# Graph convolution with residual and layer norm: a new order for the first batch and a new end

**Profiler page.** The page is one execution under the profiler, slowest core; times in us unless marked ns, Lnnn a source line. Parts: engine busy times, 40 slices in busy tenths (PEclk is TensorE's granted clock), DMA queues, the critical chain, the costliest instruction groups (busy, mean ns, idle before and its releaser), DMA issues.

```text
span 233.6 us, 3900 instructions; the slowest of 8 cores (231.4 to 233.6 us)
## 1 busy us (share of the span) xinstructions
PE 219.3 (94%) x1079; PEld 183.7 (79%) x1079; DVE 175.8 (75%) x375; ACT 111.9 (48%) x188; POOL 24.5 (10%) x42
## 2 busy tenths in 40 slices
PE   6799899899997999999999999999999999999970
PEld 6786688688786888888888888888888888888860
DVE  4465899993999699984975589976776579757883
ACT  2476989420324689622232888621133797502211
POOL 1000000000101330001021230001022230001222
PEclk9999999999999999999999999999999999999996
DMA  4899210500000002800500004000000004000013
GB/s 98 291 264 317 70 45 0 164 18 1 0 3 0 0 1 74 332 1 3 176 5 0 0 3 181 1 3 0 0 0 0 4 1 180 1 3 0 0 65 116
DMA packets 6181, 14.15 MB, mean 61 GB/s; under 512 B 528, under 2 KB 528, under 8 KB 5776
## 3 DMA queue, kind: packets, MB, share of 16 engines
q1 hardware_dynamic: 6160, 13.91, 18.2%
HBM read 9.71 MB, written 4.19 MB: 60 GB/s over the span
## 4 chain that ended last, share of the span: by engine, by line
PE 68%; DVE 11%; issue 6%; DMA 6%; ACT 3%; SPq 2%; POOL 1%; DVEq 1%; POOLq 0%; ACTq 0%
PE p_main L341 9%; PE p_main L345 9%; PE p_main L340 9%; PE p_main L467 8%; PE p_main L469 8%; PE p_main L468 8%; DMA x_sb<-w2t 6%; PE p_at L332 4%; ACT yh L638 2%; PE p_stat L467 2%; PE p_stat L469 2%; PE p_stat L468 2%; DVE resid L824 1%; PE p_agg L426 1%; DVE w2l L717 1%
## 5 line engine op out<-in xcount | busy, mean ns | idle before, releaser
L340 PE MATMUL p_main<-ath,w1h 128*128 128x512 f32 x128 | 50.5, 395 | 1.3 <-ACT rr L572 1.3
L341 PE MATMUL p_main<-ath,w1l 128*128 128x512 f32 x128 | 49.9, 390 | 0.0
L345 PE MATMUL p_main<-atl,w1h 128*128 128x512 f32 x128 | 49.3, 390 | 0.0
L467 PE MATMUL p_main<-w2h,rh 128*128 128x512 f32 x96 | 38.6, 402 | 0.0
L469 PE MATMUL p_main<-w2h,rl 128*128 128x512 f32 x96 | 37.5, 391 | 0.0
L468 PE MATMUL p_main<-w2l,rh 128*128 128x512 f32 x96 | 37.4, 390 | 0.0
L901 DVE TENSOR_TENSOR rl<-rr,rh 128x512 fp32r<-128x512 f32 x32 | 22.1, 689 | 12.6 <-ACT rr L572 12.5
L340 PEld LDWEIGHTS p_main<-ath,w1h 128*128 128x128 f32 x128 | 24.0, 188 | 6.8 <-issue 1.7
L345 PEld LDWEIGHTS p_main<-atl,w1h 128*128 128x128 f32 x128 | 24.0, 188 | 5.4 <-issue 0.3
L341 PEld LDWEIGHTS p_main<-ath,w1l 128*128 128x128 f32 x128 | 24.0, 188 | 4.8
L638 ACT ACTIVATE yh<-centred,small 128x512 fp32r<-128x512 f32 x15 | 10.8, 722 | 33.4 <-POOL small L1009 17.7
(11 more groups left out here) (123 smaller groups left out, 352.9 us busy)
## 6 DMA issues: line engine op xcount, KB each, us to landing
x_sb<-x SPq DMA_DIRECT2D x3, 1024.0 KB, 6.9
out<-t_sb SPq DMA_DIRECT2D x3, 1024.0 KB, 4.7
adjt_sb<-adjt SPq DMA_DIRECT2D x4, 256.0 KB, 4.5
x_sb<-x SPq DMA_DIRECT2D x2, 512.0 KB, 7.0
resid<-w1t SPq DMA_DIRECT2D x2, 512.0 KB, 10.9
x_sb<-w2t SPq DMA_DIRECT2D x1, 1024.0 KB, 14.2
t_sb<-w2t SPq DMA_DIRECT2D x1, 1024.0 KB, 9.5
out<-t_sb SPq DMA_DIRECT2D x4, 256.0 KB, 2.5
```

The lines of the kernel that those rows point to most:

```text
L340: pe.matmul(p_main[ht % MAIN][:], w1h[:, dt, cols], ath[:, dt], start=dt == 0, stop=False)
L341: pe.matmul(p_main[ht % MAIN][:], w1l[:, dt, cols], ath[:, dt], start=False, stop=False)
L345: last = pe.matmul(p_main[ht % MAIN][:], w1h[:, dt, cols], atl[:, dt], start=False, stop=dt == DT - 1)
L467: pe.matmul(acc, rh[:, ht, rows], w2h[:, ht, piece.cols], start=ht == 0, stop=False)
```

**Starting point.**

- median of 3 runs: 236.06 us (235.3 to 262.49)
- the profiled execution, its own time: 235.12 us
- its span, slowest core: 233.6 us
- TensorE (PE) busy, 1079 matmuls: 219.3 us, 94% of the span
- VectorE (DVE) busy: 175.8 us, 75%
- ScalarE (ACT) busy: 111.9 us, 48%
- granted TensorE clock, 8 cores: 0.989 to 0.996

**Computes.**

```python
H = (adj != 0); w = adj[:, 0, :]
Dn = 1 / einsum('nce,ne->nc', H, w); Be = 1 / H.sum(axis=1)      # 0 where the sum is 0
def conv(v, W, b):
    m = Be[:, :, None] * einsum('nce,nch->neh', H, v @ W.T)
    return Dn[:, :, None] * einsum('nce,neh->nch', H, m) + b
h = relu(conv(x, W1, b1))                      # 512 -> 1024
h = (h - mean(h)) * rsqrt(var(h) + 1e-5) * gamma + beta
y = conv(h, W2, b2) + x                        # 1024 -> 512
out = layer_norm(x + y)                        # no gain and no bias
```

**Change tried.** In the first batch ScalarE splits no w2 tile ahead of the relus; both engines split them at other places of the loop. VectorE multiplies three beta tiles ahead of the loop and adds the hidden tiles 5 to 7, with the squares of 4 to 6, behind it; beta, the first residual and the split of beta's sum move ahead of the first norm, other residuals behind it. TensorE makes the next transposes later, the statistics and the second aggregations earlier. In the last batch the second graph is aggregated in a bank of p_main, the last graph is split into 320 and 192 columns instead of 256 and 256, VectorE's steps have another order, and the last scaling becomes a subtraction and a product, the product shared by VectorE (320 columns) and ScalarE (192), each part with a store of its own. Declarations of semaphores are left out.

```diff
...
+        T_AT, FOLD_AT, BETA_AT, Y_AT, EARLY_BETA = (0, 5), (1, 3), (2, 2), ((2, 5), (3, 3)), 3
+        LATE_ADD = 5
+        LAST_CUT = 320
+        SCALE_CUT = 320
         BE_STEPS, D_STEPS, VAR1_STEPS, SUM_STEPS = 3, 9, 6, HT - 1
@@ -201,12 +208,13 @@
             found = []
             for g in range(GB):
                 if b == NB - 1 and g == GB - 1:
-                    for half, agg_acc in enumerate((p_prep, p_stat)):
-                        cols = slice(half * DI // 2, (half + 1) * DI // 2)
-                        found.append(Piece(GB * b + g + half, g, cols, True, p_at[half], agg_acc))
+                    for part, agg_acc in enumerate((p_prep, p_stat)):
+                        cols = (slice(0, LAST_CUT), slice(LAST_CUT, DI))[part]
+                        found.append(Piece(GB * b + g + part, g, cols, True, p_at[part], agg_acc))
                 else:
                     y_acc = p_main[(HT + g) % MAIN] if g < MAIN else p_stat
-                    found.append(Piece(GB * b + g, g, slice(0, DI), False, y_acc, p_agg))
+                    agg_acc = p_main[HT % MAIN] if b == NB - 1 and g == 1 else p_agg
+                    found.append(Piece(GB * b + g, g, slice(0, DI), False, y_acc, agg_acc))
             return found
         def x_loads(b):
@@ -281,10 +289,12 @@
                 if g < GB - 1:
                     sp.wait_ge(norm_ready, GB * (NB - 1) + g + 1)
+                    sp.dma_start(out[NB - 1, :, g], t_sb[:, g]).then_inc(stored, 16)
                 else:
-                    sp.wait_ge(end_ready, 1)
-                sp.dma_start(out[NB - 1, :, g], t_sb[:, g]).then_inc(stored, 16)
+                    sp.wait_ge(end_ready, 2)
+                    sp.dma_start(out[NB - 1, :, g, :SCALE_CUT], t_sb[:, g, :SCALE_CUT]).then_inc(stored, 16)
             sp.wait_ge(stored, 16 * (NB - 1 + GB))
+            sp.wait_ge(end_stored, 16)
         @block.tensor
@@ -410,9 +420,12 @@
                   .then_inc(stats_done, 1)
             def aggregate_y(b, piece):
-                if piece.agg_acc is p_agg and piece.n > 0:
-                    pe.wait_ge(t_ready, piece.n)
+                if b == NB - 1 and piece.g == 1:
+                    pe.wait_ge(centred_ready, piece.n)
+                elif piece.agg_acc is p_agg and piece.n > 0:
+                    pe.wait_ge(t_ready, piece.n - 1 if b == NB - 1 and piece.g == 2 else piece.n)
                 acc = piece.agg_acc[:, piece.cols]
                 of_y = piece.n % 2
                 if piece.halved:
@@ -432,16 +445,16 @@
             def between_terms(b, i, ht, first, last_batch):
                 of_batch = pieces(b)
-                if i == 0 and ht == (3 if first else 1) and not last_batch:
+                if (i, ht) == (T_AT if first else (0, 1)) and not last_batch:
                     transpose_operator(b + 1)
-                if (i, ht) == (1, 6 if first else 2):
+                if (i, ht) == (FOLD_AT if first else (1, 2)):
                     statistics(b, last_batch)
-                if (i, ht) == (2, 5) and first:
+                if (i, ht) == BETA_AT and first:
                     weight_beta()
-                if (i, ht) == ((3, 2) if first else (2, 4 if last_batch else 3)):
+                if (i, ht) == (Y_AT[0] if first else (2, 4 if last_batch else 3)):
                     aggregate_y(b, of_batch[0])
-                if (i, ht) == (3, 6) and first:
+                if (i, ht) == Y_AT[1] and first:
                     aggregate_y(b, of_batch[1])
                 if i == GB and ht == 2:
@@ -595,9 +608,8 @@
             split_at(0, 3)
             split_w1(3)
             act.wait_ge(consts_loaded, 16)
-            split_w2(0)
-            split_w2(1)
-            split_w2(2)
+            split_w2_after = {1: (0, 1), 2: (2,), 3: (3,), 4: (4,), 5: (5,), 6: (6, 7)}
             def body(b, first, last_batch):
                 for ht in range(HT):
@@ -612,8 +624,9 @@
                         scale_edges(b + 1)
                     if ht == 6 and not last_batch:
                         scale_last_graphs(b + 1)
-                    if first and ht < HT - 3:
-                        split_w2(ht + 3)
+                    if first:
+                        for of_w2 in split_w2_after.get(ht, ()):
+                            split_w2(of_w2)
                 if not last_batch:
                     copy_gt(b + 1)
                 if first:
@@ -641,6 +654,13 @@
                         last_norm(b, i - 2)
             batches(body)
+            g = GB - 1
+            act.wait_ge(rstd2_ready, GB * NB)
+            act.wait_ge(end_ready, 1)
+            act.activation(t_sb[:, g, SCALE_CUT:], resid[:, g, SCALE_CUT:], ACT.Copy, scale=rstd2[:, g:g + 1])\
+               .then_inc(last_part_ready, 1)
+            act.wait_ge(last_part_ready, 1)
+            act.dma_start(out[NB - 1, :, g, SCALE_CUT:], t_sb[:, g, SCALE_CUT:]).then_inc(end_stored, 16)
         @block.vector
@@ -886,13 +906,14 @@
             split_at(0, 3)
             split_w1(3)
             dve.wait_ge(consts_loaded, 16)
-            split_w2_after = {0: (0, 1), 1: (2, 3), 3: (4,), 4: (5,), 6: (6, 7)}
+            for ht in range(EARLY_BETA):
+                add_beta(ht)
+            split_w2_after = {1: (0, 1), 2: (2,), 3: (3,), 4: (4,), 5: (5,), 6: (6,), 7: (7,)}
             residual_after = (3, 4)
-            beta_after = (0, 1, 3, 4)
             def body(b, first, last_batch):
                 of_batch = pieces(b)
@@ -900,9 +921,10 @@
                     dve.wait_ge(r_ready, HT * b + ht + 1)
                     dve.tensor_tensor(rl[:, ht], rr[:, ht % RS], rh[:, ht].bitcast(F32), ALU.subtract)\
                        .then_inc(rl_ready, 1)
-                    add_tile(b, ht)
-                    if ht > 1:
-                        add_square(b, ht - 1)
+                    if not first or ht < LATE_ADD:
+                        add_tile(b, ht)
+                        if ht > 1:
+                            add_square(b, ht - 1)
                     if ht == 1 and not first:
                         before = pieces(b - 1)[-1]
                         add_residual(b - 1, before)
@@ -912,8 +934,9 @@
                     if first:
                         for of_w2 in split_w2_after.get(ht, ()):
                             split_w2(of_w2)
-                        if ht in beta_after:
-                            add_beta(beta_after.index(ht))
+                        if ht == 4:
+                            for of_w2 in range(EARLY_BETA, HT // 2):
+                                add_beta(of_w2)
                     if ht == 2 and not last_batch:
                         edge_scales(b + 1)
                     if ht == 3:
@@ -922,23 +945,23 @@
                         scale_operator(b + 1)
                     if ht in residual_after and not first:
                         residual(b, residual_after.index(ht))
+                if first:
+                    for ht in range(LATE_ADD, HT):
+                        add_tile(b, ht)
+                        add_square(b, ht - 1)
                 sum_blocks(b, 0)
                 add_square(b, HT - 1)
                 sum_blocks(b, 1)
                 if first:
-                    add_beta(4)
-                    add_beta(5)
+                    for ht in range(HT // 2, HT):
+                        add_beta(ht)
+                    residual(b, 0)
+                    split_sum()
                 else:
                     residual(b, 2)
                 first_norm(b)
-                if first:
-                    add_beta(6)
-                    add_beta(7)
-                    residual(b, 0)
-                    split_sum()
-                    residual(b, 1)
                 centre(b, of_batch[0])
-                residual(b, 2 if first else 3)
+                residual(b, 1 if first else 3)
                 for i, piece in enumerate(of_batch[:GB - 1] if last_batch else of_batch):
                     if i > 1:
                         graph_statistics(of_batch[i - 2])
@@ -947,14 +970,19 @@
                     if i > 1:
                         graph_variance(b, i - 2)
                     split_y(piece)
-                    add_beta_term(b, i)
-                    if first and i == 1:
-                        residual(b, GB - 1)
+                    if not last_batch:
+                        add_beta_term(b, i)
+                    elif i < 2:
+                        add_beta_term(b, 2 * i)
+                        add_beta_term(b, 2 * i + 1)
+                    if first and i < 2:
+                        residual(b, i + 2)
                     if last_batch and i == 1:
                         shift_last()
                     if i > 0:
                         add_residual(b, of_batch[i - 1])
-                        piece_statistics(of_batch[i - 1])
+                        if not last_batch or i < 2:
+                            piece_statistics(of_batch[i - 1])
```

(24 more changed lines are left out.)

**Effect.** Change in run time: -1.3%.

The changed kernel takes 232.78 us, median of 4 runs (232.15 to 233.42), against 235.68 us before. The ratio is 0.9867 with a 95% interval of 0.9843 to 0.989: 1.3% faster, by the ratio some 3.1 us, about 1 us short of the forecast sum.

A forecast was written before the change was run, and what follows sets the result against it. TensorE was taken to bound the kernel, busy 219.3 of 233.6 us; its idle time in the first batch (3.2 us) and the end (0.9 us) sum to 4.1 us, 236.06 to 232.0 us, range 230.2 to 235.0.

The forecast's parts named there:

- forecast sum: First batch 3.2 us plus end 0.9 us: 4.1 us in all, from 236.06 to 232.0 us.
- First batch, 3.2 us forecast: TensorE's three first-batch waits of 1.4, 1.3 and 0.8 us go; 3.2 of the 3.5 us counted as won.
- The first wait: First batch: TensorE's 1.3 us wait for rr goes, as ScalarE splits no w2 tiles ahead of the first relu.
- the other two: First batch: TensorE's waits for t_sb, 1.4 us, and g_sb, 0.8 us, go through VectorE's and TensorE's new order.
- g_sb came 3.6 us earlier: First batch: g_sb some 3 us earlier and its reader two steps later, so the 0.8 us wait goes.
- the first centring: First batch, VectorE: centring some 4 us earlier, outweighing the earlier second aggregation; the 1.4 us wait for t_sb goes.
- The rival, late w2 splits that starve the first projection: w2 splits behind the loop's last tiles starve the first projection for 5 us: 237 us; slower given 0.06.
- The end, 0.9 us forecast: Last batch: earlier normalisation 0.4 us, shared scaling 0.2 us, narrower last part 0.3 us; together 0.9 us.
- The last part normalised 0.4 us earlier: Behind the last projection: VectorE, busy with statistics, normalised it late; about 0.4 us comes back.
- The last scaling shared, 0.2 us: End of the last batch: the last scaling, 0.55 us over 512 columns, is shared, winning 0.2 us.
- A narrower last part, 0.3 us: Last graph: the narrower last part shortens three steps on the path by an estimated 0.3 us in all.
- The freed bank, forecast to remove little: Last batch: the freed bank removes little; no size was given.

**Why the prediction was right about the gain and wrong about the end.**

**Main cause.** The kernel became faster because TensorE, which sets its time, no longer waits in the first batch: its idle time between 23 and 75 us fell from 3.6 to 0.2 us. With the first batch's new order alone the kernel took 232.03 us against 235.33 us, ratio 0.987, the ratio of the whole change (0.9867). With the new end alone it took 235.71 us, ratio 1.0015.

**First batch, 3.2 us forecast: right.** The order alone gave 3.3 us between the medians, 3.1 us by the ratio. TensorE had waited three times in the first batch: for the first relu, for the operand g_sb of the next transposes, and for the addition (t_sb) that empties the bank of the second aggregation. The first wait is separate from the other two, as assumed. It (forecast to go, 1.3 us, its size on the slowest core) came from ScalarE, which split three w2 tiles ahead of the relu and waited up to 2.1 us for the load of w2 before it could. With these splits put back on ScalarE alone the wait returned, 1.5 us on the core where ScalarE waited 2.05 us for the load and none where it waited 0.25 us, while the other two waits stayed away; that kernel's ratio was 0.9904, which overlaps the change's. The forecast named the splits and not the load behind them. g_sb came 3.6 us earlier (forecast: some 3 us), the first centring (the subtraction of the mean behind the first norm) 4.5 us earlier (forecast: some 4 us). No run undoes VectorE's part of the order by itself, so the share of these two waits, 1.4 us for t_sb and 0.8 us for g_sb, is argued from the traces and not shown by a run.

**The rival, late w2 splits that starve the first projection: it did not happen.** TensorE was busy for 12.00 of the 12 us from 35 to 47 us, in which the first projection runs from 37.37 us on.

**The time, 232.0 us forecast and 232.78 us measured: partly luck.** The forecast started from 236.06 us, the middle one of three runs, of which one had taken 262.49 us. Sixteen later runs of the kernel before had a median of 235.33 us; the sum of 4.1 us taken from there gives 231.2 us.

**The end, 0.9 us forecast: this step failed; it gave nothing.** Its terms one by one:

- *The last part normalised 0.4 us earlier.* It came 0.47 us earlier, but VectorE then did the third graph's statistics while TensorE aggregated, and the addition behind the aggregation started 0.53 us late instead of 0.11 us: 0.42 us given back. The forecast took a gap away in front of one step and didn't look at where the work that had filled it went. Putting those statistics behind the addition only moved the wait: GpSimd then had the third graph's root to do just when the last graph's was due, the last store was issued another 0.4 us later, and the kernel's ratio was 0.991.
- *The last scaling shared, 0.2 us.* Worth nothing. It needs a subtraction ahead of it, beside which GpSimd's pow took 0.65 instead of 0.55 us, and from the last addition to the last store's issue it took 2.87 us shared and 2.81 us unshared. The forecast compared widths of one step, not the path through GpSimd.
- *A store in two parts.* The forecast had no term for it. The parts landed in 2.7 and 2.8 us on an undisturbed core, one whole store of the same graph in 2.6 us. With the last graph scaled and stored in one piece the end took 7.4 to 7.5 us on six cores, where it took 7.6 to 7.7 us before and at least 7.65 us with the parts.
- *A narrower last part, 0.3 us.* The three steps were shorter by 0.24 us (0.67 to 0.56, 0.42 to 0.36, 0.43 to 0.36 us), but matmuls of 192 columns follow each other in 0.112 us, those of 256 in 0.12 and those of 320 in 0.147 us, so the uneven cut makes the projections ahead of them longer: from the first to the end of the last they took 7.56 us, and 7.40 us with the cut at 256. With that cut the kernel's ratio was 0.9868: no difference.
- *The freed bank, forecast to remove little.* TensorE's wait of 0.4 us for t_sb in the last batch went with the new end. But the last projection ended no earlier for it, at 221.4 to 222.1 us over the cores, against 221.5 to 222.0 us with the old end behind the new first batch.

Together: from the last projection to the last issue 4.63 us instead of 4.9 us (before: the last issue, 0.33 us long, ended at 231.14 us), and 0.3 us more until the store landed on an undisturbed core. So 4.1 us became about 3.1.

What stays open: on some cores the last stores landed in 3.4 to 4.9 us instead of 2.5 to 2.9 us, and no run was made to find out why. Where a landing took over 4 us, both cores of a neighbouring pair were late: cores 0 and 1 of the changed kernel, 2 and 3 as well as 6 and 7 of the kernel with ScalarE's old splits, 2 and 3 with the new end alone, 4 and 5 with the cut at 256. The split store alone isn't the reason: on these cores the whole 256 KB stores of the three graphs before were late too, 3.3 to 3.9 us in the median instead of some 2.5 us, and with the first batch's order alone, where every store is whole, cores 6 and 7 had 3.6 and 3.4 us. In the profiled execution of the changed kernel the two cores hit were the slowest, so a part of the missing 1 us may be this.

**What to carry to other kernels.**

Where one engine sets the time, list its waits and find for each what its releaser was doing instead, and what the releaser was itself waiting for, as ScalarE for the load of w2 here. Moving that work to a place where the releaser has time won nearly the whole waits here, 3.4 of 3.6 us of idle time. At the end of a kernel the chain runs through all engines: a step moved ahead there pays only if the engine's displaced work doesn't land in front of a later step of the same chain, on that engine or on the next one in it. Splitting a short last step and its store between engines can come out at zero or below: here it needed one more step, and the parts landed no sooner than the whole.

**What was unexpected of the hardware.**

Narrow matmuls hardly follow each other faster: 0.112 us for 192 columns, 0.12 us for 256, 0.147 us for 320. The Trainium skill's page "TensorE: Matmul & The Clock Gate", section "LDWEIGHTS (loading the stationary operand)", gives a load's time as its columns divided by 1.2, in ns, an estimate of 107 ns for the 128 columns here, and its section "Back-to-back issue gap" lets the load and the matmul set the spacing together. The 0.112 us lies close to that estimate, but the trace's own rows of these loads last 0.19 us and overlap each other. No run here changes the load, so it isn't shown that the load sets this spacing.

GpSimd's pow on one column mostly took 0.55 us, also with VectorE's addition of the residual beside it. Beside VectorE's subtraction over 512 columns it took 0.65 us, and 0.80 us beside that subtraction and two small steps, with the third graph's statistics put behind the last addition.
